# Hybrid layer on one core: both expert mixings and the distance attention in one block, relu before the share, experts split once, gate with tokens on partitions

### What is the reference?

```python
x = x + attn_a(_layernorm(x), ...)     # causal attention, convolution, causal attention, output projection
x = x + ffn(_layernorm(x), ...)
x = x + attn_b(_layernorm(x), ...)
x = x + ffn(_layernorm(x), ...)

def attn_b(x, Wq, bq, Wk, bk, Wv, bv, Wo, bo):
    q, k, v = x @ Wq + bq, x @ Wk + bk, x @ Wv + bv
    dist_sq = sum(q*q)[:, :, None] + sum(k*k)[:, None, :] - 2.0 * einsum('bqd,bkd->bqk', q, k)
    attn = softmax(exp(-dist_sq), axis=-1)
    return einsum('bqk,bkd->bqd', attn, v) @ Wo + bo

def ffn(x, gate_w, gate_b, expert_w, expert_b):
    gate = einsum('bsd,ed->bse', x, gate_w) + gate_b
    _, idx = top_k(gate, 2)
    counts = zeros(8).at[idx.reshape(-1)].add(1.0)      # over all tokens of all batches
    expert_out = relu(einsum('bsd,ehd->bseh', x, expert_w) + expert_b)
    return einsum('bseh,e->bsh', expert_out, counts) / idx.size
```

### What was edited?

ffn1, the distance attention and ffn2 become one block: each engine's program runs from one into the next. An expert's relu is applied unscaled, into a ring of tiles (4 in ffn1, 8 in ffn2), and VectorE multiplies by the share as it adds. The expert weights are loaded and split in the output projection, between its batches 3 and 6, into tiles that both mixings read. The gate product has the tokens on partitions, so its rows are not turned. The first three units of ffn2 and of the distance attention start while the last batch before is still being normalised. The weights of the distance attention are split in batch 1 of ffn1. Copies of xt for the value product are dropped. The TensorE and ScalarE programs of the output projection, and TensorE's of the distance attention, have their loops over batches written out.

```diff
 def each_batch(eng, step, head=1):
...
-    with eng.Fori(0, (B - 2 * head) // 2) as t:
...
+    if 2 * head < B:
+        with eng.Fori(0, (B - 2 * head) // 2) as t:
...
 class Gate:
...
-        for i, (wi, xi) in enumerate(PASSES):
-            for k in range(KT):
-                mm = pe.matmul(self.banks[0][:, :], self.sh.gate_w[wi][:, k, :],
-                               self.sh.xt[:, xi, k, bass.ds(S * b, S)], start=(i == 0 and k == 0),
...
         for j in range(TT):
-            mm = pe.transpose(self.banks[1][:, NE * j:NE * (j + 1)], self.rows[:, j * P:(j + 1) * P],
-                              self.sh.ident[0:NE, 0:NE])
+            at = 2 * NE * j
+            for xi, columns in ((0, 2 * NE), (1, NE)):
+                for k in range(KT):
+                    mm = pe.matmul(self.bank[:, at:at + columns], self.sh.xt[:, xi, k, bass.ds(S * b + P * j, P)],
+                                   self.sh.gate_parts[:, k, 0:columns], start=(xi == 0 and k == 0),
...
     def keep(self, dve, b):
...
+        dve.tensor_tensor(gates, halves[:, :, 1, :], self.sh.gate_b[:, :].unsqueeze(1).broadcast_to([P, TT, NE]),
+                          ALU.add).then_inc(self.s_part, 1)
+        dve.wait_ge(self.s_part, b + 1)
+        dve.tensor_tensor(gates, halves[:, :, 0, :], gates, ALU.add).then_inc(self.s_kept, 1)
...
 def project_out(...)
...
                 context.load_rest(sp)
-                sp.wait_ge(s_wlo, 1)
-                sp.wait_ge(context.s_ratio, KT * B + 2)
-                sp.dma_start(sh.experts[:, :, :, :], experts.rearrange("(k p) e n -> p k e n", p=P)).then_inc(sh.s_experts, 16)
+                sp.dma_start(raw[:, :, :, :], experts.rearrange("(k p) e n -> p k e n", p=P)).then_inc(s_experts, 16)
...
             def _(pool):
...
+                    e = first_to_split(b)          # 0, 2, 4, 6 for batches 3 to 6
+                    if e is not None:
+                        pool.wait_ge(ln.s_tokens, TT * (b + 1))
+                        for e in (e, e + 1):
+                            split_weights(None, pool, raw[:, :, e, :], sh.expert_parts[0][:, :, e, :],
+                                          sh.expert_parts[1][:, :, e, :], None, 0, s_split_hi, s_split_lo, e + 1)
...
             def _(act):
...
+                        for e in (e, e + 1):
+                            split_weights(act, None, raw[:, :, e, :], sh.expert_parts[0][:, :, e, :], None,
+                                          s_experts, 16, s_split_hi, None, 0)
...
-def mix_experts(nc, sh, name, expert_b, out, spare, rounded, load_ahead=None):
+class Experts:
...
+    def relu(self, act, b, u):
+        e, m = u // KT, u % KT
+        act.wait_ge(self.s_made, self.UNITS * b + u + 1)
+        if not (is_first(b) and u < len(self.ring)):
+            act.wait_ge(self.s_acc, self.UNITS * b + u + 1 - len(self.ring))
+        act.activation(self.ring[u % len(self.ring)], self.unit_bank[u % 4][:, :], ACT.Relu, bias=self.bias[:, m, e:e + 1]).then_inc(self.s_relu, 1)
+
+    def add(self, dve, b, p, u):
...
+            dve.scalar_tensor_tensor(out=self.acc[p][m], in0=self.ring[u % len(self.ring)], scalar=self.share[:, e:e + 1],
+                                     in1=self.acc[p][m], op0=ALU.mult, op1=ALU.add).then_inc(self.s_acc, 1)
...
-def distance_attention(nc, sh, bias, bias_o, spare, rounded):
+def finish_layers(nc, sh, dist_w, bias, bias_o, expert_b, out, spare, rounded):
...
             def _(pool):
...
+                    if isinstance(b, int) and b == 1:
+                        for c in range(4):
+                            cut = slice(c * D, (c + 1) * D)
+                            split_weights(None, pool, raw[:, :, cut], wp[0][:, c], wp[1][:, c], None, 0, s_whi, s_wlo, c + 1)
...
             def _(dve):
...
-                    if not last:
-                        copy_x(b + 1)
...
+                ffn2.choose(dve)
+                ffn2.take_share(dve)
...
             def _(pe):
...
+                def step1(b, p, half, first, last):
+                    for u in range(EU):
+                        ffn1.unit(pe, b, u)
+                        if first and u == 5:
+                            ffn1.total(pe)
...
+                            if u == 1:
+                                ffn1.turn_back(pe, b - 1, 1 - p)
+                            if u == 13:
+                                ln1.turn(pe, b - 1)
+                each_batch(pe, step1, head=2)
...
                 project(0, 0)
+                ln1.turn(pe, LAST)
...
-                each_batch(pe, step, head=2)
-                ln.turn(pe, B - 1)
-                pe.wait_ge(ln.s_lo, KT * B)
-                gate.multiply(pe, B - 1)
-                gate.turn(pe, B - 1)
+                each_batch(pe, step, head=B // 2)
+
+                def step2(b, p, half, first, last):
+                    for u in range(EU):
+                        if first and u in (2, 3):
+                            pe.wait_ge(s_added, TT * B + u - 3)
+                        ffn2.unit(pe, b, u)
+                        if first:
+                            if u == 3:
+                                ln.turn(pe, LAST)
+                            if u == 6:
+                                pe.wait_ge(ln.s_lo, KT * B)
+                                gate.multiply(pe, LAST)
+                            if u == 11:
+                                pe.wait_ge(gate.s_kept, B)
+                                ffn2.total(pe)
+                        elif u == 1:
+                            ffn2.turn_back(pe, b - 1, 1 - p)
+                each_batch(pe, step2, head=2)
...
```

More of the change, by code:

```diff
@@ L569, with __init__ @@
 class ContextBuffers:
-    def __init__(self, spare, rounded, experts):
+    def __init__(self, sh, spare, rounded, sums):
         at = KT * TAPS * D
@@ L577, in __init__ @@
         self.spare = spare
-        self.inverse = [experts[:, k, 2:4, :].rearrange("p e d -> p (e d)") for k in range(KT)]
-        self.sums, self.bias = experts[:, 0, 4, 0:H * S // P], experts[:, 1, 4, :]
+        self.inverse = [sh.inverse_rows[:, k, :] for k in range(KT)]
+        self.inverse_rest = [self.ratio(0, k) for k in range(KT)]
+        self.sums, self.bias = sums, sh.out_b[:, :]
     def ratio(self, b, k):
@@ L661, in load_rest @@
         for k in range(KT):
-            self.load(sp, B - 2, k)
+            self.load(sp, B - 2, k, self.inverse_rest)
         sp.wait_ge(self.s_inverse, 1)
@@ L666, in load_rest @@
         for k in range(KT):
-            self.load(sp, B - 1, k)
+            self.load(sp, B - 1, k, self.inverse_rest)
     def invert_last(self, dve):
@@ L1084, with __init__ @@
 class Gate:
[L1087 to L1091, removed]
+    def __init__(self, sh, name, bank):
+        self.sh, self.bank = sh, bank
+        self.s_made, self.s_kept, self.s_part = [sh.semaphore(f"{name}_{n}") for n in ("made", "kept", "part")]
@@ L1126, in project_out @@
-def project_out(nc, sh, context, gate_b, experts):
+            pe.wait_ge(self.s_kept, b)
+        for j in range(TT):
+            at = 2 * NE * j
[3 more added lines that the diff above has]
+                                   self.sh.gate_parts[:, k, 0:columns], start=(xi == 0 and k == 0),
+                                   stop=(xi == 1 and k == KT - 1), skip_group_check=True)
@@ L1128, in project_out @@
+def project_out(nc, sh, context, gate_w, gate_b, experts, spare):
     with ExitStack() as ctx:
@@ new lines, in store, with clear, choose @@
+    def store(self, sp, b):
+        sp.wait_ge(self.s_added, KT * (b + 1))
+        sp.dma_start(self.out[b].rearrange("(j p) d -> p j d", p=P),
+                     self.sh.x[:, bass.ds(TT * b, TT), :]).then_inc(self.s_stored, 16)
+    def clear(self, pool):
+        diagonal = self.beats.rearrange("p t e j -> p t (e j)")[:, :, ::NE + 1]
+        pool.memset(diagonal, 0.0).then_inc(self.s_clear, 1)
+    def choose(self, dve):
+        dve.wait_ge(self.s_clear, 1)
+        g = self.sh.gates
+        for e in range(NE):
+            for lo, hi, op in ((0, e, ALU.is_ge), (e + 1, NE, ALU.is_gt)):
+                if lo < hi:
+                    dve.tensor_tensor(self.beats[:, :, e, lo:hi], g[:, :, lo:hi],
+                                      g[:, :, e:e + 1].broadcast_to([P, B * TT, hi - lo]), op).then_inc(self.s_beats, 1)
+        dve.wait_ge(self.s_beats, 2 * NE - 2)
+        dve.tensor_reduce(self.rank, self.beats, AX.X, ALU.add).then_inc(self.s_rank, 1)
+        dve.wait_ge(self.s_rank, 1)
+        dve.tensor_scalar(self.chosen, self.rank, TOP_K - 0.5, None, ALU.is_lt).then_inc(self.s_chosen, 1)
+        dve.wait_ge(self.s_chosen, 1)
+        dve.tensor_reduce(self.won[:, :], self.chosen.rearrange("p t e -> p e t"), AX.X, ALU.add).then_inc(self.s_won, 1)
@@ new lines, in total, with take_share, unit @@
+    def total(self, pe):
+        pe.wait_ge(self.s_won, 1)
+        pe.matmul(self.back_bank[0][:, 0:NE], self.ones[:, :], self.won[:, :], start=True, stop=True).then_inc(self.s_count, 1)
```

(176 more changed lines are left out.)

386 lines of the change are left out of this document (113 added, 273 removed).

### What does the profiler show before the change?

The page is one execution under the profiler, slowest core; times in us unless marked ns, Lnnn a source line. Parts: engine busy times, 40 slices in busy tenths (PEclk is TensorE's granted clock), DMA queues, the critical chain, the costliest instruction groups (busy, mean ns, idle before and its releaser), DMA issues. The chain is left out here.

```text
span 1492.4 us, 32063 instructions
## 1 busy us (share of the span) xinstructions
PE 1366.8 (92%) x10532; PEld 1014.8 (68%) x10532; DVE 974.1 (65%) x1899; ACT 765.8 (51%) x1267; POOL 254.7 (17%) x504
## 2 busy tenths in 40 slices
PE   5968999999898999999978699998899998599998
PEld 4856666666576665666667488886788777488886
DVE  5756888888434788888859556566566665644444
ACT  2322777777521577777733355554535334255554
POOL 4100112221200112222322201010222221300000
PEclk9995999999998699999989799999899999799999
DMA  7995678777376567777631000000000000000000
GB/s 273 372 393 157 161 174 202 192 188 197 105 239 194 117 163 183 194 194 192 167 102 57 29 1 1 0 0 1 4 1 1 0 0 1 0 15 15 28 29 29
DMA packets 103592, 163.09 MB, mean 109 GB/s; under 512 B 11296, under 2 KB 53920, under 8 KB 102240
## 3 DMA queue, kind: packets, MB, share of 16 engines
q1 hardware_dynamic: 102624, 161.29, 38.2%
q0 software_dynamic: 896, 0.92, 0.2%
HBM read 94.01 MB, written 67.63 MB: 108 GB/s over the span
## 5 line engine op out<-in xcount | busy, mean ns | idle before, releaser
L872 DVE TENSOR_REDUCE block_max<-bank 128x4 f32<-128x512 f32 x640 | 407.9, 683 | 95.2 <-PE bank L929 94.4
L846 ACT ACTIVATE attn_probs<-bank 128x512 f32<-128x512 f32 x640 | 348.6, 598 | 188.7 <-PE bank L929 186.8
L936 PE MATMUL bank<-k,q 48*128 48x512 f32 (+3 forms) x1024 | 312.7, 401 | 22.6 <-PEq L278 12.5
L949 PE MATMUL bank<-q,k 49*128 49x512 f32 (+3 forms) x1024 | 300.6, 372 | 2.9 <-DMA q<-q_parts 1.5
L1311 ACT ACTIVATE spare<-bank,ffn_bias_e,ffn_share 128x512 f32<-128x512 f32 x256 | 199.2, 780 | 190.2 <-PE bank L1405 165.0
L1405 PE MATMUL bank<-xt_sb,ffn_w 128*128 128x512 f32 (+1 forms) x1024 | 287.4, 403 | 6.4 <-POOL rounded L1289 6.4
L1349 DVE TENSOR_TENSOR spare<-spare 128x512 f32<-128x512 f32 x224 | 154.3, 691 | 176.0 <-ACT spare L1311 175.9
L949 PEld LDWEIGHTS bank<-q,k 49*128 49x128 f32 x1024 | 164.9, 193 | 101.0 <-ACT attn_probs L846 88.8
L1405 PEld LDWEIGHTS bank<-xt_sb,ffn_w 128*128 128x128 f32 x1024 | 195.1, 193 | 51.8 <-POOL rounded L1289 6.6
L929 PE MATMUL bank<-later,pick 64*128 64x128 bf16 (+2 forms) x1280 | 203.5, 243 | 0.0
L936 PEld LDWEIGHTS bank<-k,q 48*128 48x128 f32 x1024 | 170.8, 198 | 42.1 <-DVE block_max L872 23.2
(11 more groups left out here) (148 smaller groups left out, 1583.3 us busy)
## 6 DMA issues: line engine op xcount, KB each, us to landing
k<-k_parts SPq DMA_DIRECT2D x128, 192.0 KB, 3.6
q<-q_parts SPq DMA_DIRECT2D x128, 192.0 KB, 3.7
attn_v<-v_ones SPq DMA_DIRECT2D x64, 256.0 KB, 3.9
weighed<-attn_raw SPq DMA_DIRECT2D x64, 256.0 KB, 2.0
q_parts<-qkv_out_parts SPq DMA_DIRECT2D x16, 512.0 KB, 5.8
k_parts<-qkv_out_parts SPq DMA_DIRECT2D x16, 512.0 KB, 4.9
v_ones<-qkv_v SPq DMA_DIRECT2D x8, 1024.0 KB, 7.6
spare<-weighed SPq DMA_DIRECT2D x32, 256.0 KB, 4.2
```

What stands on the lines that cost most here:

```text
L846: act.activation(probs[r % 2][:, u, :], exp_bank[exp_bank_of(r, u)][:, :], ACT.Exp, scale=SCALE).then_inc(s_exp_read, 1)
L872: dve.tensor_reduce(out, blocks, AX.X, ALU.max).then_inc(s_max_read, 1)
L936: pe.matmul(max_bank[bank_of(u)][:, c:c + w], q[r][at:at + ROWS, h, qt * P:(qt + 1) * P], k[r][at:at + ROWS, h, 0:w], start=(c == 0), stop ...
L949: pe.matmul(exp_bank[exp_bank_of(r, u)][:, c:c + w], k[r][at:at + ROWS + 1, h, kt * P:(kt + 1) * P], q[r][at:at + ROWS + 1, h, kt * P:S], ...
```

### How long did it take before?

| | |
|---|---|
| time, median of 3 runs | 1492.63 us (1491.14 to 1493.43) |
| profiled execution: its own time, its span | 1494.02 us, 1492.4 us |
| mean granted TensorE clock | 0.944 of full speed |
| busy share of the span | PE 92%, DVE 65%, ACT 51%, POOL 17% |
| matmuls of the mixings, line 1405 | 287.4 us for x1024 and 162.2 us for x512, a mean of 403 and 399 ns of one |
| line 1311, ScalarE relu of a mixing, 128x512 | x256, 780 ns of one |
| line 1349, VectorE sum of a mixing, 128x512 | x224, 691 ns of one |
| line 1608, VectorE fused multiply and subtract of the distance attention, 128x512 | 686 ns of one |
| a unit of a mixing at full clock, from its start at 1030.25 to the next start at 1031.64 us | 1.39 us |
| gate of one batch in the distance attention: six matmuls (line 1099), four turns (line 1116) | 1.94 us, 0.41 us |
| eight transposes of 128x128 in the same stretch (line 145) | 1.03 us |
| copies of xt on VectorE for one batch (line 1575) | 1.42 us |

### What did the forecast say?

TensorE was taken as busy throughout the middle of a mixing, so savings lie at seams where it waits, then runs at a lower clock. 12 + 10 + 20 + 6 - 5 = 43 us, so 1450 us, from 1434 to 1468 us.

### Did it help?

Faster: a run takes 1.1% less time than it did.

| | before | after |
|---|---|---|
| time, median of five runs each | 1491.14 us (1485.33 to 1493.43) | 1476.66 us (1473.12 to 1480.67) |
| profiled execution: its own time, its span | 1494.02 us, 1492.4 us | 1478.88 us, 1477.3 us |
| mean granted clock | 0.944 | 0.940 |

The ratio is 0.9894, with a 95% interval of 0.9871 to 0.9917: faster by 14 us, where 43 us were forecast, and outside the range of 1434 to 1468 us.

The account below looks back on a forecast made before the run.

Parts of the forecast that it names:

- the gate in the distance attention: In the distance attention, the gate's product stays near 2 us and loses its 0.41 us turn and a gap: 6 us saved.
- Into ffn1: Seam into ffn1: six units fit in TensorE's 6.94 us wait for the ranking, which should shorten: 12 us saved.
- Into the distance attention: Seam ahead of it: of 21 us about 8 is full-clock work, and normalising the last batch runs beside it: 10 us saved.
- Into ffn2: Seam into ffn2: twelve units, 17 us, run during the last batch's normalising, gating and ranking; 2 us waiting stays: 20 us saved.
- Output projection: There the splits, 10 us of GpSimd and 4 of ScalarE, arrive with VectorE busy 9.93 of 10 us: 5 us lost.
- The way in which it would have ended slower: Fused multiply-add near 1.3 us, not 0.69: VectorE needs 27 us a batch against TensorE's 23.5, near 1506 us; slower: 0.04.

### Why was the prediction wrong?

The forecast was 1450 us, 43 us less than before, and the kernel took 1476.66 us. The direction was right; one term of the sum had the wrong sign.

**The failed step: the gate in the distance attention.** It was said that the gate's product "stays near 2 us" and loses its turn and a gap, "with the copies gone, 6 us over the distance attention". The new form was priced by the transposes, 0.13 us each at full clock, as if the clock were given. Instead the stretch from its first scores to its last output product grew from 210.42 to 225.81 us, and its mean granted clock fell from 0.98 to 0.90. The gate's new form has sixteen matmuls of 16 or 8 columns. They stand behind a wait of 0.93 us, eight matmuls of two columns that sum the norms, and two of 512 columns. In a batch that shows it they took 2.97 us, with a granted clock of 0.72 over them, and the 32 output products behind them took 9.84 us instead of 3.65 + 3.76. These output products alone took 73.7 us over the stage instead of 60.7. The clock has two levels, 1.2 and 2.4 GHz, so a mean between them is part of the stretch at each. This is the main cause, and it is shown from both sides. With the six matmuls of 512 columns put back in that stage, and the rest of the change kept, the kernel took 1459.51 us and the stage 208.46 us at 0.98. The narrow gate put alone into the kernel before raised its median from 1489.40 to 1508.25 us; in the profiled execution, the fastest, the stage was 9.6 us longer. And in this place it is the few columns that do it: the same sixteen matmuls with 256 columns each, nearly all never read, gave 1458.24 us and a stage of 208.68 us. The narrow matmuls don't do it wherever they stand: moved between the output products they left the sixteen products behind them at 3.73 or 3.74 us in every batch. So the term was a loss of 15 us where a gain of 6 was forecast, 21 of the 27 us by which the forecast missed. The smaller part of that term is that with a gate that keeps the clock the stage gains only about 2 us (208.5 and 208.7 us against 210.4). Seven turns of 0.41 us are 2.9 us in all, and the copies that went were VectorE's: TensorE waited for none of them in this stage.

The Trainium skill, page "TensorE: Matmul & The Clock Gate", section "Part 1: The HAM clock gate (the "warmup" mystery)", says that TensorE's clock is halved or not by how busy the engine has lately been. The trace agrees on the seams: in the stretch that leads into the distance attention TensorE was busy for 17.73 of 28.54 us at a clock of 0.76 before, and for 15.66 of 20.09 us at 0.92 after. By that rule alone a run of matmuls with hardly any idle time looked safe. The rows of this case show that it need not be: TensorE is busy for 2.97 of 2.97 us while the clock falls, and had waited only 0.93 us ahead of the norms.

**Into ffn1: 12 us forecast, 9.9 measured** (206.15 to 196.26 us from the last gate to the last unit). The reason held: the 6.94 us wait for the ranking is gone. VectorE's fourteen comparisons took 2.96 us here instead of 11.69, with GpSimd's splits no longer beside them. What is left of the seam is a wait of 2.34 us for GpSimd's fill of a tile, and the low clock: the first 36 matmuls took 11.26 us, against 8.66 us for 36 at full clock.

**Into the distance attention: 10 us forecast, 8.4 measured** (28.54 to 20.09 us). TensorE starts at once, but then waits 4.43 us for VectorE, which has the last batch's residual, moments and tokens to make ahead of the folded weights. So the step held, and the sum missed this wait.

**Into ffn2: 20 us forecast, 21.4 measured** (217.77 to 196.34 us). Twelve units ran ahead of the ranking as forecast, and 1.56 us of waiting stayed where 2 us were forecast.

**Output projection: 5 us lost forecast, 6.1 measured** (67.78 to 73.92 us). VectorE's subtractions that form the rests of the context (the inputs of the output projection), line 689 before and 687 after, slowed from 682 to 1130 ns:

```profile
L689 DVE TENSOR_TENSOR rounded<-spare,rounded 128x512 fp32r<-128x512 f32 x12 | 7.7, 682 | 0.0
```

```profile
L687 DVE TENSOR_TENSOR rounded<-spare,rounded 128x512 fp32r<-128x512 f32 x12 | 13.1, 1130 | 0.0
```

That is 5.4 us on an engine that is busy for 60.91 of the stage's 73.92 us, while GpSimd's work there rose from 15.23 to 26.98 us. Two of them took 1.28 us in the three batches with no split of the expert weights beside them, and 3.07 to 3.09 us in the three with one, and TensorE waited 2.51 us for the last of them. This is read from the rows; no run has the splits elsewhere. The Trainium skill, page "SBUF — State Buffer", section "Who interferes with whom", says that a VectorE instruction with two inputs in SBUF contends with a GpSimd instruction that reads SBUF; these rows and the fourteen comparisons agree. The narrow gate stands in this stage too, and its clock went from 0.86 to 0.82. How much of the 6.1 us is the gate's was not tried.

**The way in which it would have ended slower** was a fused multiply-add of 1.3 us. It took 756 ns, against 691 ns for the plain sum, and TensorE never waited for it in the middle of a mixing.

### What carries over to other kernels?

A matmul that streams few columns can cost more than its own time. Here sixteen of them did so behind a wait and eight more of two columns each, and cost no clock between wide ones. Where such matmuls follow one another, look at the granted clock of the wide ones behind them, and price the new form by a whole batch, not by itself. When a stage gets longer while its busy share rises, read the clock by stretch ahead of the waits. Where the narrow form can't be avoided, more columns may pay: here 256 in place of 16 or 8, nearly all zeros, took the kernel from 1476.66 to 1458.24 us.

### What did the runs show that was not expected?

- TensorE's granted clock fell under back-to-back matmuls with no idle time among them, 0.72 over the 2.97 us of the gate, and stayed low into 32 matmuls of 258 columns (0.73 over the 9.7 us behind them). In another batch the gate took 2.25 us at a clock of 1.00, and the clock fell behind it. In the seam into ffn2 the same sixteen took 1.84 us between matmuls of 512 columns, and the clock stayed at 1.00.
- Moved between output products, the sixteen narrow matmuls took 2.03 us at a clock of 1.00, and the stage had a clock of 0.96. In a batch with a dip the first sixteen output products, right behind the norms, took 5.41 us, and the sixteen behind the gate 3.73 us. Such dips came in three of the six batches between the first and the last, with no narrow gate ahead of them. Whether the stretch of the norms alone is enough for a dip, or it takes the extra 0.98 us wait for VectorE that this place brought, stays open.
- Fourteen small comparisons of VectorE took 11.67 us beside GpSimd's subtractions and 2.98 us without them, in the seam into ffn2.
